# A drain of TensorE's pipe in the steps of a scan, signalling ScalarE in place of the last product

**Profiler page.** How to read it: one execution, slowest core, us unless ns; L and a number is a source line. 1 busy time by engine, 2 the same in 40 slices (tenths; PEclk the granted TensorE clock), 3 DMA queues, 4 the chain that set the end, 5 groups by cost and what they waited for, 6 DMA issues and landing times. The chain is left out here.

```text
span 714.4 us, 27247 instructions
## 1 busy us (share of the span) xinstructions
PE 592.5 (83%) x10479; PEld 449.8 (63%) x10479; DVE 435.9 (61%) x2041; ACT 392.0 (55%) x1112; POOL 404.6 (57%) x459
## 2 busy tenths in 40 slices
PE   2888888888779999999998767777767987799993
PEld 1556555555567776776766643433335977799992
DVE  1666666666557777777866325455565744355777
ACT  4666666666414555555554423222325866689883
POOL 4444555544428888898877421444443677656552
PEclk9999999999989999999999978555556999999997
DMA  7355656554596776667666033332111223222653
GB/s 256 120 208 210 225 194 224 214 207 180 222 275 181 215 205 182 192 199 197 190 174 210 4 137 106 112 122 68 36 52 38 58 81 85 71 63 73 217 176 111
DMA packets 111946, 108.73 MB, mean 152 GB/s; under 512 B 7136, under 2 KB 85472, under 8 KB 111440
## 3 DMA queue, kind: packets, MB, share of 16 engines
q1 hardware_dynamic: 107120, 97.66, 42.9%
q0 software_dynamic: 4320, 8.89, 3.7%
q10 hardware_dynamic: 384, 0.52, 0.2%
HBM read 59.43 MB, written 45.52 MB: 147 GB/s over the span
## 5 line engine op out<-in xcount | busy, mean ns | idle before, releaser
L515 POOL TENSOR_TENSOR sc<-sc,mx 128x1024 f32<-128x1024 f32 x64 | 121.0, 1897 | 46.8 <-DVE mx L673 46.8
L406 POOL TENSOR_SCALAR QD<-q_all,mask 128x128 f32<-128x128 f32 x126 | 88.5, 714 | 98.5 <-DVE pre L361 95.2
L673 DVE CUSTOM_DVE_ANT_0 sc<-banks,s2t 128x128 f32<-128x128 f32 x512 | 112.0, 286 | 43.5 <-PE banks L566 42.1
L1213 POOL DMA_INDIRECT expert_outputs<-yr,xr x71 | 75.5, 1063 | 60.6 <-issue 33.3
L1198 POOL DMA_INDIRECT expert_inputs<-rows,slotu x64 | 64.0, 1000 | 70.1 <-ACT h L1128 64.7
L731 ACT ACTIVATE PT<-banks 128x512 f32<-128x512 f32 x128 | 69.6, 596 | 60.5 <-PE banks L579 60.5
L1146 ACT ACTIVATE hid<-banks,w1b 128x128 f32<-128x128 f32 x284 | 80.7, 367 | 23.3 <-PE banks L1089 18.0
L352 DVE COPY s2stage<-banks 128x512 f32<-128x512 f32 (+1 forms) x90 | 76.6, 852 | 16.6 <-PE banks L253 16.6
L1128 ACT ACTIVATE h<-banks,bias 128x32 f32<-128x32 f32 x128 | 36.8, 287 | 87.3 <-PE banks L420 78.8
L253 PE MATMUL banks<-RK,QD 32*128 32x128 f32 x1024 | 78.5, 454 | 3.9 <-DVE s2stage L352 0.9
L1110 PE MATMUL banks<-w2b,hid 128*128 128x128 f32 x568 | 76.9, 279 | 5.7 <-ACT hid L1146 5.4
(11 more groups left out here) (145 smaller groups left out, 1065.5 us busy)
## 6 DMA issues: line engine op xcount, KB each, us to landing
s_scratch<-s2stage SPq DMA_DIRECT2D x32, 1024.0 KB, 4.8
s2t<-s_scratch SPq DMA_DIRECT2D x64, 512.0 KB, 4.8
xr<-expert_inputs SPq DMA_DIRECT2D x71, 64.5 KB
xz<-in_xz SPq DMA_DIRECT2D x8, 512.0 KB, 5.8
yb<-expert_outputs SPq DMA_DIRECT2D x16, 256.0 KB
w2all<-in_w2b SPq DMA_DIRECT2D x8, 320.0 KB
w1a<-in_w1b SPq DMA_DIRECT2D x8, 258.0 KB
k_all<-in_xT SPq DMA_DIRECT2D x1, 2048.0 KB, 10.4
```

Source lines behind the costliest of these rows:

```text
L406: op = pool.tensor_scalar(QD[G % 3][:, :, h, :], q_all[:, :, quad(G)].rearrange("p b t -> p t b"), mask[:, h:h + 1], None, ALU.mult)
L515: pool.tensor_tensor(sc[U % RING][:], sc[U % RING][:], mx[U % RING][:].unsqueeze(2).broadcast_to([P, HH, T]), ALU.subtract)\
L673: op = dve.tensor_tensor_reduce(out=sc[r][:, h, :], in0=ps[2 * (U % 2) + h // 4][:, h % 4 * T:(h % 4 + 1) * T], in1=s2t[r][:, h, :], scale ...
L1213: pool.indirect_dma_start(yg_dram, bass.IndirectOffsetOnAxis(xr[k][:, D:].bitcast(U32), 0), yr[k][:], None).then_inc(s_ys[k], 16)
```

**Old kernel.**

| | before |
|---|---|
| median of 3 runs | 681.4 us (680.54 to 684.69) |
| span of the profiled execution | 714.4 us |
| TensorE busy (products) | 592.5 us, 83% |
| VectorE, ScalarE, GpSimd busy | 435.9, 392.0, 404.6 us |
| second scan, first to last tanh start | 421.7 to 543.9 us |
| the 128 tanh | 287 ns each |
| ScalarE idle before them, until TensorE | 78.8 us, 119 times |

**Task.**

```python
def _L0_cond2_ref(x, h0, Wx, Wh, b):            # second scan; x: 32 x 128 x 128, h0: 32 x 128
    xp = jnp.einsum('ntd,dh->nth', x, Wx) + b
    def step(prev_h, xp_t):
        next_h = jnp.tanh(xp_t + prev_h @ Wh)
        return (next_h, next_h)
    _, h = jax.lax.scan(step, h0, jnp.swapaxes(xp, 0, 1))
    return jnp.swapaxes(h, 0, 1)
...
x = x + _L0_attn_ref(_L0_cond_ref(cond_1024, x, ...), ...)
x = x + _L0_ffn_ref(_L0_cond2_ref(x, cond_1024, ...), ...)   # top 2 of 8 experts, 128 -> 512 -> 128
```

**Modification.**

`drain()` on TensorE waits until the matmuls issued before it have left the pipe. For the steps in the set, the count that ScalarE waits on is raised by the drain and no longer by the last of the four products. Everything queued behind them is issued after the drain.

```diff
         behind_scan = [(NCH - 2, k) for k in range(2 * JT) if scatter_step(NCH - 2, k) >= T]
+        behind_scatter = {scatter_step(c, k) + x for c in range(NCH - 1) for k in range(2 * JT) for x in (0, 1)}
...
                         if scan_on:
                             t = m * TC + j
                             pe.wait_ge(s_h2, t + 1)
-                            column_products(pe, r, j * B, (j + 1) * B, wh2, before(m, j), False, True).then_inc(s_r, 1)
+                            sums = column_products(pe, r, j * B, (j + 1) * B, wh2, before(m, j), False, True)
+                            if t in behind_scatter:
+                                pe.drain().then_inc(s_r, 1)
+                            else:
+                                sums.then_inc(s_r, 1)
```

**Effect.** Run time went up by 4.4%.

| | before | with the drains |
|---|---|---|
| median | 682.72 us (680.54 to 684.69, 4 runs) | 712.4 us (709.4 to 713.95, 4 runs) |
| ratio | | 1.0444 (95%: 1.0408 to 1.048) |
| profiled execution: time, span | span 714.4 us | 712.02 us, span 709.9 us |
| second scan, first to last tanh start | 122.3 us in that execution | 117.7 us |

The account below looks back on a forecast made before the run. The second scan's chain of states was taken as the bound, its long steps held beside scatters. Delayed work adds 25 x 0.27 = 7 us, a lifted hold could give -4 us; likeliest 688 us, range 668 to 699.

Parts of the forecast that it names:

- the way of the signal: Second scan, TensorE to ScalarE: a drain's signal might go past what holds a matmul's; the strongest opposing case, at 666 us.
- the work held back: Drained steps of the second scan: products queued behind the state's start about 0.40 us after them, not 0.13, 0.27 later.
- A step takes 1.06 us now, so a floor of 1.02 costs little.: Second scan, clock 0.50: drained steps can't go under 1.02 us, against 1.06 now; if the hold is lifted, -4 us.
- The slack of 0.57 us in the long steps: Second scan: ScalarE's wait between products' end (483.13) and its start (483.70) takes up the drain's 0.27 us delay.
- A scatter holds the signal of a product for up to 1.4 us after its start.: Second scan's long steps: ScalarE starts 1.44 or 1.36 us after the scatter, though products end earlier; work behind isn't the cause.
- 0.40 us from the products to the start of the work behind, then 0.62 us to the next products.: Drained steps, TensorE: 0.34 plus 0.06 of a signal, then 0.62 to the next state's products, a floor of 1.02 us.
- A quarter of the steps pay 0.27 us, 7 us in all.: Of the 101 drained steps, those without a held step following pay the delay: 25 x 0.27 = 7 us.
- The other side: the drain's signal comes sooner, 666 us.: Second scan: 50 long steps fall from 1.25 to 0.85 us (-20), short ones grow (+5); faster by over 1%: 0.28.
- held signals: Second scan: ScalarE's start is held up to 1.44 us after a scatter's start, although the state's products have ended.

**Why the prediction was wrong.**

The forecast was 688 us (668 to 699), slower, for drains in 101 of 128 steps of the second scan; measured were 712.4 us against 682.7, 30 us slower. The side was right, the size and most of the reasons were not.

**The main cause.** With a drain in every step TensorE's next instructions arrive too late, and it works at the low clock for most of the drained steps. In the scan's last 101 steps a fresh trace of the kernel before has 69.6 us and the changed kernel 98.9, which is 29.4 us and so the whole difference. Twelve steps that hold a late arrival are over 1.13 us: 21.2 us together, 13 more than twelve steps of 0.69. The other 89 average 0.873 us and not 0.689, which makes 16.

**The late arrivals.** The pauses are in the middle of groups of products, the longest 2.74 us, and they come after every 256 of TensorE's instructions or a multiple of that. One transfer of kind instruction, 16 KiB on a queue of its own, belongs to each such block. TensorE never began a block less than 1.2 us after its transfer's end, in 156 cases over ten traces of the kernel and its variants, and at the long pauses the distance was 1.2 to 1.6 us. What differs is the transfer's start: 3.9 us after the start of the block before on average with the drains, 1.4 us without. That the drains bring this about, and not the scatters, the way of the signal or the work held back, is shown by three changes. With the scatters moved out of the scan, the drains still took these steps from 68.5 to 90.4 us, and the kernel from 738.0 to 756.2. With the drain kept but the signal on the last product again it took 709.8 us. With the drain at the end of each step, where it holds back nothing of its own step, it still took 700.9 us.

The Trainium skill, page "Runtime: NRT & Kernel Launch", section "Instruction fetch mechanics", says that the engines' instruction memory is refilled in blocks of 16 KiB, 256 instructions, by a DMA queue of the sequencer's own, and that this is mostly hidden. The traces agree with the size and with the count: 80 transfers of 16 KiB, and 254 to 257 instructions (or a multiple) from one pause to the next. "Mostly hidden" fits the kernel before, where three of them cost 0.2 to 0.3 us each in the scan, and not the one with drains. Page "Perfetto Trace Analysis", section "Tensor Engine Instruction (MATMUL, LD_WEIGHTS)", says that the sequencer pushes an instruction into a queue and is then free for the next. A drain would take this lead away, and so the transfer would be asked for later; this reason for the later start is an argument, and no run here shows it.

**"A step takes 1.06 us now, so a floor of 1.02 costs little."** This is the step that failed, and with it the sum, which priced a drain as work held back alone (7 us) and put both the late instructions (13 us measured) and a fall of the clock at nothing. The 1.06 was read from a profiled execution with a span of 714.4 us, when the timed ones took 681, and that gap was in plain sight. In the fresh trace of the same kernel, with a span of 682.1 us, the steps take 0.68 us at full clock and the scan 88.9 us, not 122.3: the missing 32 us were all in the scan. The slack of 0.57 us in the long steps, which was to take up the drain's delay, is not there in the fresh trace, whose span is that of the timed executions.

**"A scatter holds the signal of a product for up to 1.4 us after its start."** True in that one execution and in no other trace: not in the fresh one, with products under a running scatter and the tanh 0.34 us after their start, nor in the runs that kept a product's signal beside drains and scatters. Why that execution had it stays open, and also whether a drain's signal would pass it.

**"0.40 us from the products to the start of the work behind, then 0.62 us to the next products."** The first term was right: 0.42 us to ScalarE measured, and the work behind starts with the tanh. The second was taken as TensorE's own work; it was the wait for the tanh of the state, and measured 0.42 to 0.43 at the same clock. The floor is 0.87 us, not 1.02. At full clock the drained plain step is 0.70 us, only 0.02 more than before.

**"A quarter of the steps pay 0.27 us, 7 us in all."** All paid something. At the price of the plain low-clock step, 0.87 for 0.68 us, 101 steps would make 19 us; the trace has 16 over the 89 other steps, since some of them ran at full clock. Of the 0.19 us, 0.06 to 0.07 is the clock by itself: without drains a step at 0.50 took 0.74 to 0.75. One of the 89, of 1.72 us, is long for two wide products of 0.63 us at the low clock.

**"The other side: the drain's signal comes sooner, 666 us."** Not so. With the drain but the signal on the last product, as before, the kernel took 709.8 us (703.5 to 710.9), against 712.4 (709.4 to 714.0): the way of the signal was worth 3 us at most.

**The clock.** The forecast took 0.50 as given on both sides. It is 1.00 before and 0.50 for most of the drained steps, so it was part of the price. One stop of the chain, 2.2 us of idle TensorE without drains, pulled the clock down for five steps only and cost 3 us in all. In the changed kernel it fell behind a step of 3.6 us and stayed down for 51 us at a stretch; with drains and no scatters it came back after three steps behind a pause of 2.2 us, and stayed down for 34 us behind one of 0.9. The low clock is thus no price of a single pause; what in the drained steps keeps it low stays open. It needs no drain: the first profile of the kernel before has 61 us of it.

**What to carry over.**

Before a trace prices a change, hold its span against the timed runs: where it is 5% longer, find the stage with the excess, or take another trace, before any step time is used. A drain inside a dense chain is not only its own 0.02 us: it puts the engine's instruction supply and its clock in play, and what it costs shows in rare long "issue" gaps that averages hide. List the step times one by one, count the instructions between the outliers, and look for a transfer of kind instruction that ends just ahead of each.

**What the hardware showed that was not expected.**

- Pauses by count: TensorE stopped for 0.4 to 2.7 us after 256 instructions or a multiple of that, in kernels with drains (one of these gaps lies ahead of their first drain). In the fresh trace of the kernel before, gaps of this kind ahead of a product are 0.2 us at most once the scan's 30th step is past.
- No block of 256 instructions began less than 1.2 us after the end of its 16 KiB transfer (156 cases); the transfers themselves took 0.9 to 2.3 us.
- Half of the drains cost a third: 51 drains +9 us, 101 drains +30 us.
- One program, two speeds of the same scan: 88.9 us, most of it at a clock of 1.00, and 122.3 us, most of it at 0.50 and with held signals, in two executions of the same kernel.
- A stop of 2.2 us at a clock of 1.00 was followed by steps at 0.50 for under 4 us, and then by 1.00 again.
